# Order of VectorE's maxima and shifts, and of ScalarE's copies and exponentials, in each slot of a causal attention

### What is the reference?

```python
q_c = _rmsnorm(x @ wq_down.T, q_norm_w)            # q_nope, q_pe from it
kv_c = _rmsnorm(x @ wkv_down.T, kv_norm_w)         # k_nope, v from it
...
scores = jnp.einsum('bqhd,bkhd->bhqk', q, k) * scale
scores = jnp.where(causal[None, None], scores, -jnp.inf)
probs = jax.nn.softmax(scores.astype(jnp.float32), axis=-1).astype(q.dtype)
out = jnp.einsum('bhqk,bkhv->bqhv', probs, v).reshape(bs, seq_len, H * VDIM)
return out @ wo.T
...
x = x + ga * attention(h)
x = x + gb * ffn(_layernorm(x) * (1 + cb) + sb)
```

### Which lines change?

In every slot VectorE makes the running maxima (and a job's row maxima) in front of the shift, and ScalarE the copies of the scores in front of the exponential. The test for a beginning job is dropped. No instruction, tile or semaphore is added or removed.

```diff
--- before.py
+++ after.py
@@ -1008,9 +1008,6 @@
 
             OUTPUTS_AT = STEPS + 1
 
-            def begins_job(n):
-                return any(STEP[m][1] == 0 for m in weighed_in[n + 1])
-
             unit_order = [("project", r) for r in range(GH)]
             for n in range(SLOTS):
                 unit_order += [("score", n, o) for o in range(2) if n < STEPS]
@@ -1323,16 +1320,12 @@
                     for r in range(GH):
                         turn_rope(r)
                     for n in range(SLOTS):
-                        if not begins_job(n):
-                            for m in weighed_in[n + 1]:
-                                shift(m)
                         if n < STEPS:
                             running_max(n)
                         for k in turned_in(n):
                             row_maxima(k)
-                        if begins_job(n):
-                            for m in weighed_in[n + 1]:
-                                shift(m)
+                        for m in weighed_in[n + 1]:
+                            shift(m)
                         for r in projected_in[n]:
                             turn_rope(r)
                         for k in early_jobs(n - 3):
@@ -1407,16 +1400,12 @@
                     for n in range(SLOTS):
                         for k in ended_in(n, 1):
                             copy_output(k)
-                        if not begins_job(n):
-                            for m in weighed_in[n + 1]:
-                                exponentials(m)
                         for r in rounded_in[n]:
                             high_part(r)
                         if n < STEPS:
                             copy_scores(n)
-                        if begins_job(n):
-                            for m in weighed_in[n + 1]:
-                                exponentials(m)
+                        for m in weighed_in[n + 1]:
+                            exponentials(m)
                         for r in projected_in[n]:
                             copy_abs(r)
                         for k in early_jobs(n):
```

### What does the profiler show before the change?

How to read it: one execution, slowest core, us unless ns; L and a number is a source line. 1 busy time by engine, 2 the same in 40 slices (tenths; PEclk the granted TensorE clock), 3 DMA queues, 4 the chain that set the end, 5 groups by cost and what they waited for, 6 DMA issues and landing times. The chain is left out here.

```text
span 1239.8 us, 16334 instructions
## 1 busy us (share of the span) xinstructions
PE 1068.2 (86%) x5376; PEld 687.8 (55%) x5376; DVE 877.3 (71%) x1347; ACT 777.5 (63%) x1214; POOL 837.9 (68%) x447
## 2 busy tenths in 40 slices
PE   5854999989999999898999989988978865599998
PEld 5743655555555544554455555555544432388887
DVE  4673899989889878787889877877764636663443
ACT  2333788878788868677778776867755544252432
POOL 2413299999989979799799987988776562513400
PEclk8876999999999999999999989989998877799999
DMA  9431001010011010110111115111221114240000
GB/s 266 152 132 49 14 8 39 16 44 21 17 46 31 25 31 24 48 31 25 34 35 54 33 47 173 52 52 35 65 60 52 33 38 162 60 136 18 18 10 26
DMA packets 77852, 68.45 MB, mean 55 GB/s; under 512 B 20212, under 2 KB 66932, under 8 KB 77512
## 3 DMA queue, kind: packets, MB, share of 16 engines
q1 hardware_dynamic: 76264, 65.43, 17.5%
q10 hardware_dynamic: 1120, 1.84, 0.5%
q0 software_dynamic: 384, 0.14, 0.1%
HBM read 39.63 MB, written 15.16 MB: 44 GB/s over the span
## 5 line engine op out<-in xcount | busy, mean ns | idle before, releaser
L1472 POOL TENSOR_TENSOR acc<-acc,ring 128x1024 f32<-128x1024 f32 x210 | 502.5, 2393 | 65.6 <-ACT ring L1388 46.0
L1388 ACT ACTIVATE ring<-ring 128x1024 f32<-128x1024 f32 x272 | 287.9, 1060 | 116.3 <-DVE ring L1276 113.7
L1276 DVE TENSOR_TENSOR ring<-ring,ps 128x1024 f32<-128x1024 f32 x272 | 326.9, 1210 | 21.1 <-PE ps L1204 19.6
L1383 ACT ACTIVATE ring<-ps 128x512 f32<-128x512 f32 x544 | 300.9, 594 | 57.0 <-DVE top L1292 33.2
L1292 DVE TENSOR_TENSOR top<-ps,top 128x512 f32<-128x512 f32 x420 | 280.9, 689 | 61.3 <-PE ps L1177 38.1
L1177 PE MATMUL ps<-QH,k_hi 128*128 128x512 f32 x544 | 246.1, 452 | 59.9 <-POOL QL L1454 38.6
L1214 PE MATMUL ps<-ring,KN 128*64 128x512 f32 x1088 | 275.1, 624 | 21.4 <-ACT Osb L1394 11.2
L1177 PEld LDWEIGHTS ps<-QH,k_hi 128*128 128x128 f32 x544 | 105.0, 193 | 205.8 <-ACT ring L1383 73.5
L1177 PE MATMUL ps<-QL,k_hi 128*128 128x512 f32 x544 | 218.2, 401 | 0.0
L1177 PE MATMUL ps<-QH,k_lo 128*128 128x512 f32 x544 | 217.6, 400 | 0.0
L1214 PEld LDWEIGHTS ps<-ring,KN 128*64 128x64 f32 x1088 | 67.0, 140 | 139.5 <-issue 109.1
(11 more groups left out here) (181 smaller groups left out, 1286.0 us busy)
## 6 DMA issues: line engine op xcount, KB each, us to landing
XW<-XS SPq DMA_DIRECT2D x256, 32.0 KB, 1.8
o_scratch<-Osb SPq DMA_DIRECT2D x32, 256.0 KB, 2.3
outputs_first<-o_scratch SPq DMA_DIRECT2D x16, 512.0 KB, 6.4
RB<-r_scratch SPq DMA_DIRECT2D x52, 128.0 KB, 2.9
X<-in_L_attn_x_dram SPq DMA_DIRECT2D x8, 512.0 KB, 9.2
QS<-qt_scratch SPq DMA_DIRECT2D x16, 256.0 KB, 3.1
RT<-in_rope_q_dram SPq DMA_DIRECT2D x16, 256.0 KB, 3.2
RC<-RC SPq DMA_DIRECT2D x64, 64.0 KB, 2.0
```

What stands on the lines that cost most here:

```text
L1276: v.tensor_tensor(piece, piece, ps[:, MB:MB + 2, :], ALU.subtract).then_inc(shifted, 1)
L1383: e.activation(ring[:, PLACE[n], o, :], ps[:, bank_of("score", n, o), :], ACT.Copy).then_inc(copied, 1)
L1388: e.activation(piece, piece, ACT.Exp, scale=SCALE).then_inc(probs_ready, 1)
L1472: e.tensor_tensor(a, before, ring[:, PLACE[m], :, :], ALU.add).then_inc(probs_summed, 1)
```

### What were the times without the change?

| | |
|---|---|
| median of 3 runs | 1245.19 us (1242.59 to 1247.19) |
| the profiled execution, its own time | 1241.59 us |
| its span in the trace | 1239.8 us |
| TensorE matmul (PE) busy | 1068.2 us, 86% |
| VectorE (DVE) busy | 877.3 us, 71% |
| ScalarE (ACT) busy | 777.5 us, 63% |
| GpSimd (POOL) busy | 837.9 us, 68% |

### What was expected?

GpSimd's sum was taken to set most of the attention stage's pace, 2.86 us a step. Lost catching up, 30 us, with waits behind maxima partly absorbed, gave about 27 us in all: 1272 us, range 1243 to 1302.

### Did it help?

Run time went up by 6.6%.

The changed kernel takes 1326.63 us (median of 4 runs, 1324.4 to 1333.23), against 1246.19 us for the kernel before beside it: slower by 80.4 us, a ratio of 1.0659 (95% interval 1.0614 to 1.0705). Its profiled span is 1322.6 us.

What follows compares the result with a forecast made beforehand.

Steps and rivals of the forecast that it cites:

- the loop that closes through the weighing: Attention stage: scores, second maximum, shift, exponential, weighing, scores close in two slots instead of about three; 5.6 us, 2.8 a slot.
- term of 0.2 us on about 150 steps: Attention steps that catch up after a stall, at VectorE's 2.59 us or GpSimd's 2.39, no longer can: 30 us.
- not full: VectorE in the attention stage has time to spare while GpSimd makes 35 steps in 100 us; no loss given.
- a steady pace: GpSimd's sum sets most of the attention stage's pace: 2.39 us bare, 2.86 us a step with its other work.
- partly absorbed: Shifts now stand behind maxima waiting for TensorE (61.3 us idle); begun jobs already had this order; no separate size.
- The strongest way to faster: ScalarE idles 113.7 us for shifts; copies first free banks earlier, TensorE runs ahead: 20 us less, 1225 us; chance faster 0.18.

### Why was the prediction right in direction and far too small?

**The main cause.** Putting the shift behind the slot's maxima, and the exponential behind its copies, makes each exponential rest on scores of its own slot, and two engines use that exponential. In both orders the weighing on TensorE was then cut loose from it: it waited for the exponential of two steps earlier and read a constant tile, with the attention's result left out. The difference between the two orders fell from 80.4 to 54.0 us. With GpSimd's sum cut loose in the same way it fell to 32.0 us. So 48 of the 80 us are the late exponential at its two users, 26 at the first and 22 at the second (in this order of cutting; GpSimd was not cut alone). With the old order also put back in 35 slots at the change of jobs (those that end a job's weighing or make a job's row maxima), 17 to 18 us were left. The 14 to 15 us that came back go with a shorter wait of TensorE for the last shift of a job before it spreads the next job's maxima, 29.8 us in place of 43.6. The last part, in the plain slots, stays open.

**Right: the loop that closes through the weighing.** The prediction counted scores, maximum, shift, exponential and weighing as a loop of two slots of about 5.6 us; the trace of the changed kernel has 5.74 us between two weighings that waited, and the weighing's matmuls stood 53.5 us for an exponential, 10.2 us before. Its term of 0.2 us on about 150 steps, 30 us, is near the 26 us that the cut took away, but in part by luck. No row gave the 150 steps. And the loop's 2.8 us a slot were compared with 2.59 us for VectorE, the sum of the durations, where the trace of the kernel before has shifts 2.32 us apart (below): with that pace the same 150 steps would have made 72 us. VectorE was also called not full from a row that counts the shift alone, 41 of 100 us; with its other operations it was busy for 87.8 us of them.

**Wrong: that the loop was the only price.** This is the step that failed: GpSimd's sum was taken as a steady pace, 2.39 us whoever feeds it, and the shifts that stand behind waiting maxima were called partly absorbed and given no time of their own, so that the total came to 27 us, less than the 30 us of the loop. But GpSimd takes its sum from the same exponential. Its idle time ahead of the 210 sums rose from 65.6 to 113.4 us, and it had little to spare to make that up: between 200 and 700 us of the kernel before it was busy for 452 of 500 us. The query parts stand behind the sums in its order. ScalarE's wait for them rose from 54.4 to 74.7 us, in front of its copies. Cutting the sum loose took 22 us of the loss away. Nor was the rest nothing: with both users cut loose, the new order still cost 32.0 us, and 14 to 15 us of them lay at the change of jobs, where shifts stand behind row maxima. The Trainium skill, "PSUM — Partial Sum Buffer", section "Engine vs sequencer instructions", calls the queues of ScalarE, VectorE and GpSimd strictly first in, first out. The trace of the kernel with both users cut and the old order in 16 slots agrees, with a shift that came only behind row maxima which had waited 4.75 us for TensorE. Against the 27 us that were forecast, 54 us lay outside the loop through the weighing.

**The strongest way to faster shows only where the shifts are late.** The prediction named it: copies no longer stuck behind an exponential that waits. With VectorE's new order alone, and ScalarE's as before, the kernel took 1387.3 us: ScalarE then stood 355 us for shifts with the copies behind it. With both it took 1326.6 us, so copies first are worth 60.7 us once the shifts are late. In the kernel before, where the shifts come early, the same half alone made the time 1288.4 us, 41 us more: there the exponentials stood behind copies that waited 129.5 us for maxima, 33.2 us before.

**The range** of 1243 to 1302 us reached 56 us above the kernel before. That would have held the two users of the late exponential, 48 us, but not the 32 us that were left with both cut.

### What carries over to other kernels?

When two independent operations of an in-order engine change places, ask of the one that moves back which engines read its result and what those engines do next: here the one that had been free of the current slot became bound to it. Price each reader by itself; the loop through the matrix engine was the visible one, and GpSimd, a reader that runs with little slack, lost about as much again here, 22 us to 26. In this kernel, work on old data in front of work that waits for new data was the faster order. The orders of two engines in a chain are tried together as well as alone, as the halves here cost 140 and 41 us and the whole 80.

### What did the runs show of the hardware that was not expected?

In the timeline of the kernel before, VectorE's next operation starts before the record of the one ahead has ended:

```profile
543.89 1.22 DVE L1276 TENSOR_TENSOR ring<-ring,ps 128x1024 f32<-128x1024 f32 x1
545.02 1.29 DVE L1292 TENSOR_TENSOR top<-ps,top 128x512 f32<-128x512 f32 x2
546.21 1.22 DVE L1276 TENSOR_TENSOR ring<-ring,ps 128x1024 f32<-128x1024 f32 x1
```

A shift and two maxima repeat every 2.32 us (546.21 - 543.89), where their mean durations add to 2.59 us (1.21 + 2 x 0.69). For a pace, starts are to be read, and not sums of durations.

TensorE's granted clock fell behind a long wait. In the kernel after it stood 3.23 us at a weighing, and a stretch of 2.3 us behind that weighing ran at half speed; the windows of TensorE (length, busy us and count, granted clock, DMA) there:

```profile
540.00:544.60 4.60, 1.51 (x4) 0.88 0.22 58
544.60:546.90 2.30, 2.30 (x7) 0.50 0.00 0
546.90:550.00 3.10, 1.61 (x7) 1.00 0.00 0
```

In the middle window the granted clock is 0.50 (1.2 GHz), behind the weighing that waited; in the next it is 1.00 again (2.4 GHz). The kernel before shows the like: after 3.12 us of standing for a query part the granted clock is 0.50 from 513 to 514 us. Over the whole span it hardly counts: the mean is 0.934 after and 0.94 before.
